# Re-searched order of all engines' steps with fewer identity and zero products in a convolution, attention and expert layer

**Profiler page.** One profiled execution on the slowest core, in us unless ns is written; L12 is line 12 of the kernel. 1 busy time (PEld: TensorE's weight loads), 2 busy tenths in 40 slices (PEclk: granted clock), 3 DMA queues, 4 the chain that ended last, 5 costly groups with the idle time before them and its releaser, 6 DMA issues.

```text
span 292.8 us, 4688 instructions; the slowest of 8 cores (291.6 to 292.8 us)
## 1 busy us (share of the span) xinstructions
PE 271.4 (93%) x1664; PEld 235.8 (81%) x1664; DVE 221.4 (76%) x473; ACT 192.2 (66%) x366; POOL 208.7 (71%) x220
## 2 busy tenths in 40 slices
PE   8998999876877999999999999999999999698996
PEld 6986798754656788789889988988988989597994
DVE  1698688799999978878878778887787885413595
ACT  2359846468799769769778777787777765401160
POOL 1034987745999879769989987988758698966321
PEclk9999999999999999999999999999999999999999
DMA  5993000200100402002202202104002004022001
GB/s 138 292 313 86 1 2 1 72 2 1 71 1 1 125 21 72 2 0 71 72 3 75 72 0 74 73 0 147 0 2 72 1 2 143 0 74 72 2 0 36
DMA packets 7534, 16.03 MB, mean 55 GB/s; under 512 B 1876, under 2 KB 3928, under 8 KB 7384
## 3 DMA queue, kind: packets, MB, share of 16 engines
q1 hardware_dynamic: 7512, 15.74, 17.4%
HBM read 15.48 MB, written 0.26 MB: 54 GB/s over the span
## 4 chain that ended last, share of the span: by engine, by line
PE 80%; DVE 9%; ACT 8%; issue 2%; POOL 1%; ACTq 0%; DVEq 0%; POOLq 0%
PE b_ps_ring L1001 20%; PE b_ps_ring L944 17%; PE b_ps_long L965 7%; PE a_ps_in L667 7%; PE b_ps_t L983 5%; PE b_ps_w L1020 4%; PE b_ps_ring L1012 4%; PE a_ps_out L600 3%; PE a_ps_out L681 3%; PE b_ps_short L965 3%; ACT b_swp L847 3%; PE c_ps_h L1247 1%; PE a_ps_in L56 1%; PE c_ps_o L1290 1%; PE c_ps_h L1290 1%
## 5 line engine op out<-in xcount | busy, mean ns | idle before, releaser
L847 ACT ACTIVATE b_swp<-b_ps_ring,bias 64x512 f32<-64x512 f32 (+1 forms) x96 | 58.8, 612 | 12.5 <-PE b_ps_ring L944 11.0
L803 POOL TENSOR_TENSOR b_swp<-b_swp,rope 128x512 f32<-128x512 f32 x32 | 41.4, 1295 | 20.2 <-ACT b_swp L847 19.7
L1001 PE MATMUL b_ps_ring<-b_both_h,tok_h 128*128 128x512 f32 (+7 forms) x128 | 39.9, 312 | 1.6 <-DVE b_both_l L915 1.6
L1001 PE MATMUL b_ps_ring<-b_both_h,tok_l 128*128 128x512 f32 (+7 forms) x128 | 40.3, 315 | 0.0
L1001 PE MATMUL b_ps_ring<-b_both_l,tok_h 128*128 128x512 f32 (+7 forms) x128 | 40.2, 314 | 0.0
L915 DVE TENSOR_TENSOR b_both_l<-b_ps_t,b_both_h 128x512 fp32r<-128x512 f32 (+1 forms) x40 | 25.3, 633 | 11.7 <-ACT b_both_h L867 11.2
L898 DVE TENSOR_TENSOR b_ps_ring<-b_ps_ring,b_swp 128x512 f32<-128x512 f32 (+1 forms) x48 | 29.2, 609 | 4.0 <-POOL b_swp L803 3.1
L867 ACT ACTIVATE b_both_h<-b_ps_t 128x512 fp32r<-128x512 f32 (+1 forms) x40 | 22.3, 556 | 13.0 <-PE b_ps_t L983 12.7
L891 DVE SCALAR_TENSOR_TENSOR b_ps_ring<-b_ps_ring,bias,rope 128x512 f32<-128x512 f32 x32 | 24.1, 754 | 5.1 <-ACT b_swp L847 5.1
L1001 PEld LDWEIGHTS b_ps_ring<-b_both_h,tok_h 128*128 128x128 f32 x128 | 24.2, 189 | 4.0 <-issue 1.5
L902 DVE TENSOR_TENSOR b_k_l<-b_ps_ring,b_k_h 128x512 fp32r<-128x512 f32 x32 | 21.9, 686 | 5.4 <-ACT b_k_h L855 5.1
(11 more groups left out here) (231 smaller groups left out, 766.4 us busy)
## 6 DMA issues: line engine op xcount, KB each, us to landing
raw_qk<-w_qk_dram SPq DMA_DIRECT2D x10, 512.0 KB, 3.8
raw_vo<-w_vo_dram SPq DMA_DIRECT2D x10, 512.0 KB, 3.8
a_x<-x_dram SPq DMA_DIRECT2D x4, 256.0 KB, 6.4
a_wi<-w_in_t_dram SPq DMA_DIRECT2D x4, 256.0 KB, 6.5
rope<-rope_dram SPq DMA_DIRECT2D x1, 1024.0 KB, 12.1
a_wo<-w_out_t_dram SPq DMA_DIRECT2D x1, 512.0 KB, 7.8
mask_late<-mask_dram SPq DMA_DIRECT2D x1, 512.0 KB, 9.9
mask_early<-mask_early_dram SPq DMA_DIRECT2D x1, 256.0 KB, 11.3
```

The source lines that it names most:

```text
L803: nc.gpsimd.tensor_tensor(swp[:, k % 2, 0:n], swp[:, k % 2, 0:n], table(1, r), ALU.mult).then_inc(sin_done, 1)
L847: ins = nc.scalar.activation(swp[to, k % 2, 0:n], ring("proj", k, p)[of, 0:n], ACT.Identity, bias=sh.bias[of, int(r < 2), head:head + 1])
L1001: ins = nc.tensor.matmul(out[:, :, to], sh.tok[x][:, b, k * P:(k + 1) * P], both[p % 2][y][:, row, :, cols], start=(b + n == 0), stop=(b = ...
```

**Starting point.**

| what | value |
| --- | --- |
| time, median of 3 runs (lowest to highest) | 294.8 us (294.49 to 294.95) |
| time of the profiled execution | 294.55 us |
| its span on the slowest core | 292.8 us (cores: 291.6 to 292.8) |
| PE, DVE, POOL, ACT busy | 271.4, 221.4, 208.7, 192.2 us |
| mean granted TensorE clock by core | 0.994 to 1.000 |
| chain that ended last, by engine | PE 80%, DVE 9%, ACT 8%, issue 2%, POOL 1% |

**Reference program.**

```python
def reference(x, ...):
    z = layernorm(x)                                  # x: [2, 1024, 256]
    xi, gate = split(z @ w_in.T, 2)                   # 512 and 512 columns
    x = x + (silu(conv(xi)) * D * silu(gate)) @ w_out.T
    h0 = layernorm(x)
    a = layernorm(h0, ln1_w, ln1_b)
    q, k, v = (a @ w + b for w, b in ((wq, bq), (wk, bk), (wv, bv)))   # 16 heads of 128
    p = softmax(causal(rotary(q) @ rotary(k).T / sqrt(128)))
    h = h0 + (p @ v) @ wo + bo
    m = layernorm(h, ln2_w, ln2_b)
    comb = top2_softmax(m @ w_gate)                   # 4 experts
    moe = sum_e comb[e] * (gelu(m @ we1[e] + be1[e]) @ we2[e] + be2[e])
    return x + h + moe
```

**Patch.** The number of zero products falls from 16 to 12. The identity products fall from 33 to 21: those ahead of the second-layer-norm transposes (`z_turn`) of half 0 and ahead of the projection `in` 1 of half 1 go, and those ahead of the first projection are halved. All numbers of the three tables are new, so all engines' orders are. The code of the steps, their sizes and their semaphores stay as they are. The core of the diff, with the tables' other lines left out:

```diff
@@ -44,8 +44,8 @@
 HUGE = 3e38
 
 
-WARM_UP = 16
-HEAT = {("z_turn", 0, 0): 6, ("tokens", 0, 0): 9, ("turn", 1, 0): 3, ("in", 0, 0): 6, ("in", 3, 0): 6, ("in", 1, 1): 3}
+WARM_UP = 12
+HEAT = {("tokens", 0, 0): 9, ("turn", 1, 0): 3, ("in", 0, 0): 3, ("in", 3, 0): 6}
 
 WHOLE = ((0, 0), (0, 1), (1, 0))
 
@@ -77,93 +77,93 @@
 CONV_AT = {
...
-    "wi_hi": [[-1986.58, -1985.58, -1763.15, -1144.31]],
-    "wi_lo": [[-585.24, -584.27, -580.4, -516.23]],
...
-    "norm": [[-589.89, -585.38], [-187.99, -187.95]],
-    "turn": [[-167.07, -167.03], [-110.42, -83.92]],
-    "x_hi": [[-1986.62, -1986.54], [-360.38, -360.34]],
-    "x_lo": [[-585.28, -585.2], [-176.38, -176.34]],
...
-    "z_turn": [[6.48, 71.37], [105.87, 254.81]],
...
+    "wi_hi": [[-4593.87, -4593.79, -4548.76, -969.36]],
+    "wi_lo": [[-585.28, -556.71, -555.11, -452.73]],
...
+    "norm": [[-592.59, -583.79], [-544.53, -199.95]],
+    "turn": [[-101.08, -101.04], [-71.69, -71.61]],
+    "x_hi": [[-4593.83, -4591.52], [-291.02, -290.98]],
+    "x_lo": [[-556.67, -556.6], [-179.77, -179.73]],
...
+    "z_turn": [[61.48, 74.19], [223.62, 223.66]],
...
 }
...
 PAIR_START = 959.21
 PAIR_PERIOD = 26.98
 PAIR_AT = {
...
-    "S": [[-56.38, -56.3, -51.99, 6.71], [-5.93, 0.92, 2.25, 15.51], [-9.79, 1.38, 2.09, 5.47], [-6.29, -6.13, 1.68, 4.33], [1.36, 1.4, 1.92, 1.96]],
...
-    "exp": [[-14.72, -14.68, 8.05, 9.77], [1.9, 2.58, 5.44, 10.66], [8.43, 8.76, 11.82, 11.9], [-2.56, 6.94, 7.32, 11.78], [8.4, 8.44, 9.74, 9.78]],
...
-    "T": [[-27.34, 8.44, 8.52, 20.76, 21.54], [16.36, 16.8, 17.11, 17.92, 28.13], [3.28, 9.94, 19.41, 20.73, 28.18], [5.73, 11.18, 15.49, 20.77, 28.26], [6.52, 12.54, 15.61, 16.85, 35.34]],
-    "p_hi": [[9.16, 12.2, 13.09, 13.84, 27.15], [6.76, 15.64, 16.56, 16.72, 33.54], [9.27, 11.98, 24.25, 24.37, 29.78], [11.74, 13.11, 24.25, 24.38, 24.54], [11.38, 12.35, 13.18, 13.22, 24.54]],
-    "p_lo": [[6.09, 11.03, 29, 33.09, 33.53], [13.14, 17.96, 25.21, 31.66, 31.87], [11.09, 25.18, 28.04, 28.82, 29.32], [17.17, 25.86, 26.24, 28.82, 29.31], [15.45, 15.49, 27.72, 28.3, 28.34]],
-    "U": [[28.63, 43.4], [28.95, 38.31], [28.7, 34.34], [28.86, 35.34], [39.23, 39.27]],
...
-    "V": [[44.05, 44.13], [53.47, 53.51], [47.71, 47.79], [47.71, 49.98], [42.59, 42.63]],
...
-    "W": [[74.5, 74.54], [66.59, 69.98], [67.63, 74.51], [69.49, 69.53], [44.24, 44.28]],
...
+    "S": [[-462.35, -282.3, -66.36, -7.27], [-6.02, -5.85, 16.3, 16.42], [-3.21, 0.62, 4.99, 8.37], [-8.78, -8.7, 1.5, 4.24], [1.27, 1.31, 8.08, 8.12]],
...
+    "exp": [[-24.58, -24.54, 1.45, 1.74], [2.9, 2.98, 7.24, 10.98], [9.63, 9.71, 13.1, 13.18], [-2.59, 9.89, 9.97, 12.7], [3.37, 9.49, 10.25, 10.29]],
...
+    "T": [[3.94, 14.25, 14.55, 20.92, 21.09], [16.38, 16.6, 23.5, 25.53, 27.56], [5.17, 10.47, 17.65, 18.24, 27.66], [5.33, 10.69, 10.85, 18.32, 27.85], [8.16, 8.74, 18.78, 21.85, 22.09]],
+    "p_hi": [[-0.54, 1.8, 13.09, 13.29, 27.15], [6.55, 11.28, 16.14, 17.04, 18.78], [10.35, 24.07, 24.23, 24.35, 32.05], [11.74, 16.23, 24.23, 24.35, 26.29], [10.73, 16.45, 16.49, 18.5, 24.35]],
+    "p_lo": [[-6.13, 18.17, 24.09, 28.12, 28.24], [25.21, 26.09, 26.25, 30.08, 33.13], [15.92, 23, 27.7, 28.76, 29.24], [17.31, 21.16, 26.5, 28.97, 30.22], [13.86, 21.38, 29.09, 29.28, 29.32]],
+    "U": [[28.63, 43.44], [28.86, 37.41], [28.72, 34.34], [28.85, 35.34], [22.13, 22.17]],
...
+    "V": [[49.22, 49.73], [50.39, 50.47], [45.34, 45.38], [48.79, 48.87], [38.23, 38.27]],
...
+    "W": [[66.92, 71.65], [64.77, 71.66], [68.02, 71.66], [64.85, 64.89], [40.77, 40.81]],
...
 }
```

More of the change, by code:

```diff
@@ L91 @@
-    "x_hi": [[-1986.62, -1986.54], [-360.38, -360.34]],
-    "x_lo": [[-585.28, -585.2], [-176.38, -176.34]],
-    "in": [[-165.59, -165.55, -164.88, -164.84, -164.28, -164.24, -129.71, -88.93], [-83.44, -83.4, -77.08, -77.04, -77, -16.54, 6.44, 6.52]],
-    "rows": [[-1601.63, -1051.93, -571.94, -388.94], [-164.16, -34.55, -12.95, -1.08]],
[4 rows of a table removed]
-    "gate": [[-1208.14, -480.37, -385.89, -164.8], [-48.47, -11.37, -10.22, 2.56]],
-    "silu": [[-830.81, -495.32, -262.95, -109.53], [-27.12, -11.22, -10.12, 64.53]],
@@ L101 @@
[L101 to L109, removed]
@@ L110 @@
-    "z_turn": [[6.48, 71.37], [105.87, 254.81]],
[L111 to L129, removed]
+    "wi_hi": [[-4593.87, -4593.79, -4548.76, -969.36]],
+    "wi_lo": [[-585.28, -556.71, -555.11, -452.73]],
+    "wo_scale": [[-472.15]],
+    "wo_hi": [[-674.37]],
+    "wo_lo": [[71.29]],
+    "stat": [[-681.01, -592.67], [-556.56, -556.52]],
@@ new lines @@
+    "aggr": [[-598.91, -592.63], [-554.47, -544.57]],
+    "eps": [[-593.08, -585.92], [-544.69, -474.2]],
+    "power": [[-79.31, -79.27], [-79.23, 54.65]],
+    "norm": [[-592.59, -583.79], [-544.53, -199.95]],
+    "turn": [[-101.08, -101.04], [-71.69, -71.61]],
+    "x_hi": [[-4593.83, -4591.52], [-291.02, -290.98]],
+    "x_lo": [[-556.67, -556.6], [-179.77, -179.73]],
+    "in": [[-82.42, -82.38, -81.97, -80.01, -79.97, -72.84, -72.8, -71.65], [-60.24, -60.2, -57.98, -57.94, -52.89, -25.4, 61.15, 61.52]],
@@ new lines @@
+    "rows": [[-3427.36, -899.98, -681.16, -598.29], [-213.53, -14.86, -13.9, 10.5]],
[4 rows of a table added]
+    "gate": [[-729.71, -681.2, -218.83, -15.13], [-14.52, -14.15, 77.92, 92.86]],
+    "silu": [[-693.32, -681.12, -290.5, -20.73], [-14.82, 9.53, 10.04, 98.5]],
+    "gated": [[-79.19, 71.02, 71.37, 71.53], [243.94, 247.85, 382.96, 383]],
+    "h_hi": [[-577.72, -222.8, -15, -14.48], [9.77, 9.81, 104.81, 119.77]],
+    "h_lo": [[71.25, 71.49, 159.58, 159.62], [282.7, 282.74, 397.64, 397.68]],
+    "out": [[14.35, 14.39], [85.54, 85.58]],
@@ new lines @@
+    "x2": [[-24.37, -8.67], [155.63, 465.11]],
+    "z_aggr": [[-22.93, -4.44], [160.71, 465.38]],
+    "z_eps": [[-21.23, -4.04], [421.63, 748.75]],
+    "z_power": [[257.18, 300.51], [616.74, 618.29]],
+    "z_norm": [[-13.52, 8.92], [469.73, 754.45]],
+    "z_turn": [[61.48, 74.19], [223.62, 223.66]],
+    "h1_f": [[91.28, 119.81], [764.4, 764.48]],
+    "h1_h": [[24.96, 136.62], [811.59, 874.86]],
+    "h1_l": [[138, 144.08], [872.21, 889.9]],
+    "exp_set": [[764.44]],
+    "own_rows": [[74.65], [173.81]],
@@ new lines @@
+    "own_x2": [[266.61], [286.79]],
+    "own_stat": [[23.74], [750.98]],
+    "own_aggr": [[107.97], [781.27]],
+    "own_eps": [[138.33], [815.3]],
+    "own_power": [[523.74], [751.62]],
+    "own_norm": [[172.48], [889.97]],
+    "own_base": [[1054.24], [1111.97]],
+    "own_turn": [[118.87], [482.9]],
+    "own_f": [[273.69], [858.74]],
+    "own_h": [[465.15], [897.98]],
+    "own_l": [[750.73], [908.05]],
+    "tokens": [[69.58, 75.92], [492.86, 492.9]],
+    "tok_hi": [[119.73, 271.85], [900.24, 938.97]],
@@ L130 @@
+    "tok_lo": [[20.59, 142.87], [925.51, 982.58]],
 }
@@ L135 @@
 PAIR_AT = {
-    "proj": [[-780.9, -588.99, -224.71, -140.6, -140.56, -73.8], [-83.32, -81.67, -77.78, -20, -18.58, -18.5], [-38.53, -25, -24.58, -10.22, -10.14, -9.46], [-25.99, -23.35, -21.68, -15.4, -15.36, -6.48], [-30.42, -25.06, -22.61, -14.67, -14.63, -4.81]],
-    "cos": [[-84.59, -67.45, -48.87, -47.3, -33.82, -33.78], [-56.44, -28.25, -21.61, -19.08, 1.94, 6.51], [-16.97, -16.73, -16.53, -10.1, -1.85, 4.73], [-19.7, -14.67, -9.91, -0.9, -0.78, 1.76], [-22.3, -14.16, -13.31, -1.04, 1.32, 2.08]],
@@ L138 @@
-    "swap": [[-249.53, -162.54, -145.93, -87.81, -20.84, -20.8], [-41.78, -39.25, -19.77, -17.72, -14.2, -13.18], [-25.16, -22.23, -22.19, -11.38, -11.3, -1.93], [-20.19, -15.32, -15.28, -7.11, -7.07, -2.69], [-29.37, -15.54, -15.5, -4.02, -2.64, -2.52]],
-    "sin": [[-171.16, -171.12, -171.08, -171.04, -169.06, -169.02], [-44.4, -28.14, -24.22, -21.11, 34.02, 36.4], [12.84, 13.85, 13.97, 28.26, 39.15, 40.91], [21.35, 27.52, 28.06, 28.46, 28.54, 40.79], [13.97, 28.26, 28.38, 28.46, 33.73, 42.34]],
@@ L140 @@
-    "add": [[-70.9, -54.28, -47.8, -39.26, -32.94, -29.67], [-55.46, -26.49, -19.56, -17.51, 3.33, 6.59], [-16.89, -16.57, -14.42, -7.68, -1.73, 6.26], [-16.18, -10.03, -3.3, -0.86, 1.16, 1.8], [-21.36, -13.81, -9.47, -1, 2, 2.45]],
-    "r_hi": [[-149.4, -143.92, -67.13, -67.09, -14.84, -14.76], [-27.37, -19.73, -15.62, -14.73, 0.13, 1.86], [-22.27, -20.26, -16.1, -10.46, -10.3, 8.72], [-17.75, -15.12, -15.04, -2.77, -2.65, -2.52], [-18.27, -14.59, -14.45, -2.68, -2.35, 7.53]],
-    "r_lo": [[-57.83, -48.83, -37.58, -37.54, -29.59, -29.55], [-23.8, -23.72, -17.44, -13.76, 6.45, 10.05], [-16.81, -13.9, -13.8, -1.81, -1.61, 7.32], [-16.06, -3.14, -3.05, -0.82, 1.64, 2.19], [-15.28, -4.24, -3.56, 0.65, 2.37, 3.99]],
@@ L143 @@
-    "S": [[-56.38, -56.3, -51.99, 6.71], [-5.93, 0.92, 2.25, 15.51], [-9.79, 1.38, 2.09, 5.47], [-6.29, -6.13, 1.68, 4.33], [1.36, 1.4, 1.92, 1.96]],
-    "max": [[-29.63, -29.51, -2.34, 3.22], [6.86, 6.9, 10.37, 10.55], [5.12, 7.24, 12.21, 15.53], [1.36, 2.67, 3.44, 12.59], [2.41, 3.95, 12.72, 12.76]],
-    "exp": [[-14.72, -14.68, 8.05, 9.77], [1.9, 2.58, 5.44, 10.66], [8.43, 8.76, 11.82, 11.9], [-2.56, 6.94, 7.32, 11.78], [8.4, 8.44, 9.74, 9.78]],
```

(43 more changed lines are left out.)

**Forecast.** TensorE was taken to bound the kernel; 2.0 us at the start, 0.7 us from identity products and 1.5 us behind the last pair summed to 4.2 us saved, so 290.6 us, range 287.0 to 295.3 us.

**Effect.** The kernel now needs 0.99% more time.

The changed kernel takes 297.69 us (median of 4, 297.01 to 298.04) against 294.85 us before: a ratio of 1.0099, interval 1.0086 to 1.0113. It is slower by about 2.8 us.

What follows compares the result with a forecast made beforehand.

Steps and rivals of the forecast that it cites:

- The start: Start of the kernel: the first projection begins at about 11.8 us instead of 13.87 us, 2.0 us saved.
- That most of this saving arrives later: Projections after the start: TensorE is busy throughout them, so most of the 2.0 us saved should arrive later.
- The removed identity products: Identity products at 45.15 us (about 1.3 us) and ahead of the projection of half 1 (about half that): 0.7 us gained.
- The entry to attention: 64 to 80 us, TensorE idle for 4.0 of 16 us: the order may win or lose a microsecond, counted as zero.
- The steady pairs: 188 to 215 us: TensorE is busy for all of a 27 us stretch, which a new order cannot shorten.
- The last pair: Behind the last steady pair, 242 to 258 us, TensorE idle for 2.35 us: earlier transposes and U gain 1.5 us.
- The way to end slower that was named beforehand: Steady pairs 3 to 6 wait about 1 us more each, the entry 1.5 us: about 296 us; slower chance 0.16.

**Why the prediction was wrong.**

The main cause of the measured slowdown (297.69 against 294.85 us) is that TensorE's granted clock falls to half under the new order, at least once on every core. The new order leaves TensorE idle ahead of the second output products and at the entry to attention, the clock falls behind those stretches, and the slowest of eight cores collects several falls. The order alone, with all products as before, took 1.0156 times the time of before; the products alone took 1.0008. On the slowest core the second output products took 7.47 us in place of 6.00, a projection 2.20 in place of 1.41, and the last pair's U 9.00 in place of 7.47, 3.8 us in all. From the first projection to the first scores a core without a fall took 63.05 us before, and the eight cores of the changed kernel took 64.5 to 66.2 us. When the idle stretches were filled with 25 identity products, the same order took 63.3 to 63.6 us on all twelve cores that could be read, and in one execution seven of eight cores ended at 291.6 to 292.2 us, against 292.7 to 295.2 us without those products.

- **The start: right in its time, too large in its saving.** It was said that the first projection would start at about 11.8 us and save 2.0 us. It started at 11.48 us on the slowest core and at 11.43 to 12.71 us on all eight. But the 13.87 us of before, from which the saving was counted, was the latest of eight cores (12.36 to 13.87 us); in the mean over the cores the saving is 1.3 us.
- **That most of this saving arrives later: wrong, and the step that failed first.** The reason given was that TensorE is busy throughout the projections. It nearly is (30.1 of 32 us in 12 to 44 us), and 2.13 us of lead reached the second output products on the slowest core. But the lead ended there: those products lost 1.47 us to the clock, and at the first scores the core was 0.27 us behind. Where the clock was held by the 25 filling products, a lead did arrive: seven of eight cores began the first scores at 75.2 to 75.8 us, against 75.7 to 76.9 before. So the step took TensorE's speed for given; the fall of the clock stood in the sum at nothing.
- **The removed identity products, counted as 0.7 us gained: no gain shows, and the step left out their other effect.** Under the old order, with the fewer products, the way from the first projection to the second output products took 40.6 to 40.9 us, against 40.3 to 40.4 us with all of them: the saved work became waiting (TensorE was busy for 1.7 to 2.1 us of 48 to 52 us on the cores whose clock held there, against 2.6 to 3.4 us). With them back under the new order the clock stayed at 1.00 from 48 to 57 us on all cores; without them four of eight fell there to about 0.66 to 0.70. Under the old order the shorter start and the removed products together came to nothing: one core without a fall ended at 291.0 us, and the slowest, with one, at 292.6 us.
- **The entry to attention, counted as zero: wrong.** With the order of the change and the products of before, on a core without a fall there, 0.5 us was lost by the first scores; a fall added 1.8 us, read from two cores of that execution that differed in little else. The profile names the gap: the transposes wait 2.7 us for VectorE's last normalization, where the longest such wait was 0.8 us before. When the first projection, its swap, the exponential table's load and the last normalization were put back, another wait grew to 5.05 us, so a single step as culprit is not shown.

```profile
PE a_ps_t L626 <- DVE a_zn L519: 1.1, 2, 0.8
PE a_ps_t L626 <- DVE a_zn L519: 3.8, 3, 2.7
```

  These are the lines of the waits before and after the change: total, times, longest.
- **The steady pairs, said to be unable to gain: right.** From the first scores to the last U, the last pair's transposes included, the changed kernel takes about 0.6 us more on every core (179.6 to 179.8 us against 179.1 to 179.2). The extra wait of 1 us in each of pairs 3 to 6, named beforehand as a way to end slower, did not occur.
- **The last pair, counted as 1.5 us gained: wrong.** Its transposes stand earlier in the list but still pass one by one through TensorE, ScalarE's copy and VectorE's subtraction, every 2.07 us (251.36, 253.43, 255.50 us), as before (250.53, 252.60, 254.67 us). Room on the other engines, which GpSimd with 13.29 of 16 us busy hardly had, does not help where each step waits for the one before. The lag was 0.87 and 0.83 us at the two U steps of the pair before and 0.83 us at the last one: no gain. The last U then ran at half clock for a time on the slowest core and took 1.53 us longer. Ahead of it TensorE was idle no longer than before (2.13 against 2.35 us in 242 to 258 us), so why the clock fell there stays open.
- **The way to end slower that was named beforehand.** It gave about 296 us by added waits in the steady pairs and at the entry to attention, with the fall of the clock as a remark without a price. That this is near the measured time is luck: the waits alone are worth about 1.1 us on a core without a fall, and the clock was the larger part. The range, up to 295.3 us, had no term for it.

The kernel before bore the warning: in its profiled execution cores 3 and 4 had a mean granted clock of 0.994, with 0.88 and 0.86 in 66 to 70 us. The Trainium skill, "TensorE: Matmul & The Clock Gate", section "HAM oscillation — how this bites in real kernels", tells of a kernel whose waits between groups of products drop TensorE to half clock, so that each next group starts slow and the cost is paid every time. These traces agree on the slow start: with the new order and the products of before, a core that fell shows a granted clock of 0.50, which is 1.2 GHz, in 70 to 74 us, and a pair of projection products there takes 1.05 us where 0.63 is usual. But the cost is not paid every time here: two of eight cores kept the clock behind the same wait. The Trainium skill, in the section "What's actually happening" of the same page, says that the monitor behind the gate runs on its own time and does not restart with the kernel. Two cores of that execution with 0.84 and 0.87 us busy of the 4 us before, one then at 1.00 and one at 0.65, fit that; no run here shows the monitor itself.

**What to carry to other kernels.**

Price TensorE's idle time by what follows it: here a fall cost 0.4 us (in the kernel before) to 1.8 us, more than the mean saving at the start. Filler products are not waste to be cut by their own duration; with an order that idles, 25 more of them shortened seven of eight cores. When the metric is the slowest of eight cores, a fall that strikes some cores and spares others is paid nearly every time (the slowest core lay at 0.977 to 0.983 of the clock in all four executions of the changed kernel), so read the granted clock of every core and not only the busy share. And compare like with like: a step's start on one core, taken against the slowest core of before, made a saving of 1.3 us look like 2.4; the time between two marks on the same core did not have this error.

**What was not expected of the hardware.**

TensorE's clock fell behind stretches that were far from wholly idle: 1.88 of 4 us busy with no single wait over 1.7 us ahead of the output products, and in the last U of one core behind waits of 0.50, 0.70 and 0.93 us. The same idle time did not always bring a fall: in the changed kernel cores 0 and 1 were both busy for 1.88 us of 48 to 52 us, and then one fell to 0.66 and the other stayed at 1.00. With the new order and the products of before, TensorE was busy for 0.83 to 1.30 us of 62 to 66 us on the eight cores of one execution; two kept the clock and six lost it.
